# LayerNorm applied on ScalarE, modulation as two 512-column operations on VectorE, and a new order of steps, in a two-layer transformer kernel

### What does this kernel compute?

```python
ga = (2 * (ga >= 0) - 1) * jnp.maximum(jnp.abs(ga), 0.25)      # gb likewise
h = _layernorm(x, axis=-1) * (1 + ca) + sa
x = x + ga * attention0(h)      # LayerNorm with gamma, beta; linear attention, 4 heads; + h
h = _layernorm(x, axis=-1) * (1 + cb) + sb
x = x + gb * moe0(h)            # top 2 of 8 experts, gelu, then a LayerNorm of (out + h)
...                             # new sa, ca, ga, sb, cb, gb for layer 1
h = _layernorm(x, axis=-1) * (1 + ca) + sa
x = x + ga * attention1(h)      # softmax attention
h = _layernorm(x, axis=-1) * (1 + cb) + sb
x = x + gb * moe1(h)            # top 2 of 8 experts plus the mean of 2 shared experts
```

### Which lines change?

A LayerNorm is now applied by ScalarE as x * rstd + shift, with both per token; GpSimd makes the shift (minus mean times rstd) with two more small operations. The modulation is one product and one sum on VectorE over all 512 columns of a group. The high half of the split of h (`high_h`) moves from VectorE to ScalarE. `gate_rows` is cut into several steps. `down`, `keep_y`, `turn_x`, `turned_x`, `shared_cols`, `shared_turn` and `shared_add` have no fixed places any more but stand in PLAN, which is new throughout.

```diff
@@ PLAN, the part ahead of the first expert unit, its end
-            "split_lo 8, next_weights 7, route_top 0 0, route_tanh 0 0, split_hi 9, split_hi 10, "
-            "route_weights 0 0, next_rows 0, rank 0 0, split_lo 9, next_weights 8, x_rows 0 0, x_rows 0 1, "
-            "split_lo 10, next_weights 9, place 0 0, next_weights 10, load_eid_act 0 0, invert 0 0, "
-            "load_eid 0 0, split_hi 11, indices 0 0, x_gblb 0 0, x_stats 0 2, gather 0 0 0, split_hi 12, "
+        "split_h 0 0, turn_h 0 1, high_h 0 1, split_lo 7, logits 0 0, copy_h 0 1, split_h 0 1, logits 0 1, "
+        "route_top 0 0, route_tanh 0 0, route_weights 0 0, rank 0 0, x_rows 0 0, x_rows 0 1, place 0 0, "
+        "load_eid_act 0 0, invert 0 0, load_eid 0 0, indices 0 0, x_gblb 0 0, next_weights 5, gather 0 0 0, "
+        "next_weights 6, next_weights 7, next_rows 0, x_gblb 0 1, x_stats 0 2, gather 0 0 1, x_stats 0 3, "
...
@@ whole_program
+                for name, *args in plan.get(u, ()):
+                    if name in ("down", "keep_y"):
+                        unit_call(name, *args)
+                    else:
+                        do(name, *args)
@@ ScalarE
+            def normed(o, src, p):
+                for t in range(TT):
+                    last = S.activation(o[:, t, :], src[:, t, :], ACT.Identity, bias=shift[p][:, t:t + 1], scale=rstd[p][:, t:t + 1])
+                return last
+
+            def x_hat(l, g):
+                act.wait_ge(sem("x_rstd"), nth(l, g))
+                normed(h_tok[g % 2], X[:, tiles(g), :], g % 2).then_inc(sem("x_hat"), 1)
+
+            def normalise(l, g):
+                p = g % 2
+                act.wait_ge(sem("x_rstd" if l else "h_rstd"), nth(l, g))
+                normed(hn[p], X[:, tiles(g), :] if l else h_tok[p], p).then_inc(sem("hn"), 1)
+
+            def x2_hat(l, g):
+                act.wait_ge(sem("x2_rstd"), nth(l, g))
+                normed(hn[g % 2], X[:, tiles(g), :], g % 2).then_inc(sem("x2_hat"), 1)
+
+            def z_hat(l, g):
+                z = yg[:, g % 2, 0, :, :]
+                act.wait_ge(sem("z_rstd"), nth(l, g))
+                normed(z, z, g % 2).then_inc(sem("z_hat"), 1)
+
+            def high_h(l, g):
+                act.wait_ge(sem("h2_tok"), nth(l, g))
...
+                S.activation(hsplit[:, g // 2, in_half(g), 0:D], hn[g % 2][:, :, :], ACT.Copy).then_inc(sem("h2_high"), 1)
@@ VectorE
-            def modulate(l, g, o, scale, shift, done):
-                p = g % 2
-                for t in range(TT):
-                    last = V.scalar_tensor_tensor(out=o[:, t:t + 1, :], in0=X[:, g * TT + t:g * TT + t + 1, :],
-                                                  scalar=mv[p][:, t, 0:1], in1=row(l, g, scale, t),
-                                                  op0=ALU.subtract, op1=ALU.mult)
-                link(last)
-                for t in range(TT):
-                    last = V.scalar_tensor_tensor(out=o[:, t:t + 1, :], in0=o[:, t:t + 1, :], scalar=rstd[p][:, t:t + 1],
-                                                  in1=row(l, g, shift, t), op0=ALU.mult, op1=ALU.add)
-                last.then_inc(sem(done), 1)
+            def modulate(l, g, h, scale, shift, done):
+                h = by_batch(h)
+                link(V.tensor_tensor(h, h, rowg(l, g, scale), ALU.mult))
+                V.tensor_tensor(h, h, rowg(l, g, shift), ALU.add).then_inc(sem(done), 1)
@@ add_ffn, layer 0
-                    for t in range(TT):
-                        last = V.scalar_tensor_tensor(out=z[:, t:t + 1, :], in0=z[:, t:t + 1, :], scalar=mv[p][:, t, 0:1],
-                                                      in1=row(l, g, "gblw", t), op0=ALU.subtract, op1=ALU.mult)
-                    link(last)
-                    for t in range(TT):
-                        last = V.scalar_tensor_tensor(out=X[:, g * TT + t, :], in0=z[:, t, :], scalar=rstd[p][:, t:t + 1],
-                                                      in1=X[:, g * TT + t, :], op0=ALU.mult, op1=ALU.add)
-                    last.then_inc(sem("x_ffn"), 1)
+                    link(V.tensor_tensor(by_batch(z), by_batch(z), rowg(l, g, "gblw"), ALU.mult))
+                    V.tensor_tensor(X[:, tiles(g), :], z, X[:, tiles(g), :], ALU.add).then_inc(sem("x_ffn"), 1)
@@ GpSimd, rstd_of
+                        O.tensor_tensor(shift[p][:, :], mv[p][:, :, 0], minus1[:, :], ALU.mult).then_inc(sem("pool_chain"), 1)
+                        chain[0] += 1
                         link(O.tensor_tensor(veps[p][:, :], mv[p][:, :, 1], eps[:, which, :], ALU.add))
-                        O.tensor_tensor(rstd[p][:, :], veps[p][:, :], neghalf[:, :], ALU.pow).then_inc(sem(name + "_rstd"), 1)
+                        link(O.tensor_tensor(rstd[p][:, :], veps[p][:, :], neghalf[:, :], ALU.pow))
+                        O.tensor_tensor(shift[p][:, :], shift[p][:, :], rstd[p][:, :], ALU.mult).then_inc(sem(name + "_rstd"), 1)
```

More of the change, by code:

```diff
@@ L361, in build @@
         rstd = [sb(f"rstd{p}", [P, TT]) for p in range(2)]
+        shift = [sb(f"shift{p}", [P, TT]) for p in range(2)]
+        minus1 = sb("minus1", [P, TT])
         hn = [sb(f"hn{p}", [P, TT, D]) for p in range(2)]
@@ L560, in do, with unit_call @@
                     steps[name](*args)
+            def unit_call(name, u):
+                kind = "_" + units[u][0] if name == "down" else ""
+                do(name + kind, u, *units[u][1:])
             plan = {}
-            for u, place, calls in PLAN:
-                plan[(u, place)] = [(name, *map(int, args)) for name, *args in (c.split() for c in calls.split(", "))]
-            def at(u, place):
-                for call in plan.get((u, place), ()):
-                    do(*call)
-            do("setup")
-            last = len(units)
-            for u in range(min(u for u, _ in plan), max(u for u, _ in plan) + 1):
-                if 0 <= u + 2 < last and units[u + 2][0] == "block" and starts_chunk(units[u + 2][3]):
-                    do("turn_x", *units[u + 2][1:])
-                    do("turned_x", *units[u + 2][1:])
-                at(u, 0)
-                if 0 <= u < last:
+            for u, calls in PLAN:
+                plan[u] = [(name, *map(int, args)) for name, *args in (c.split() for c in calls.split(", "))]
+            do("setup")
+            for u in range(min(plan), max(plan) + 1):
+                if 0 <= u < len(units):
                     do("up_" + units[u][0], u, *units[u][1:])
                     do("gelu_" + units[u][0], u, *units[u][1:])
-                at(u, 1)
-                if 0 <= u - 2 < last:
-                    what = units[u - 2]
-                    do("down_" + what[0], u - 2, *what[1:])
-                    if what[0] == "block" and ends_chunk(what[3]):
-                        do("keep_y", u - 2, *what[1:])
-                    elif what[0] == "shared" and what[2] == NSH * FC - 1:
-                        do("shared_cols", u - 2, what[1])
-                at(u, 2)
-                if 0 <= u - 4 < last and units[u - 4][0] == "shared" and units[u - 4][2] == NSH * FC - 1:
-                    do("shared_turn", units[u - 4][1])
-                    do("shared_add", units[u - 4][1])
-                at(u, 3)
+                for name, *args in plan.get(u, ()):
[3 more added lines that the diff above has]
+                        do(name, *args)
             do("finish")
@@ L1021, in split_hi @@
                 S.activation(w1[:, n, 0, :], stage[:, n % STG, :], ACT.Copy, scale=WSCALE).then_inc(sem("w1_hi"), 1)
+            def normed(o, src, p):
[18 more added lines that the diff above has]
+                act.wait_ge(sem("h2_tok"), nth(l, g))
+                if l:
+                    act.wait_ge(sem(f"x_rows0{g // 2}"), 32)
+                else:
+                    act.wait_ge(sem(f"rows_out{g // 2}"), 16)
+                S.activation(hsplit[:, g // 2, in_half(g), 0:D], hn[g % 2][:, :, :], ACT.Copy).then_inc(sem("h2_high"), 1)
             def turned_hn(l, g):
@@ L1127, in _ @@
             whole_program({
-                "setup": setup, "b2_high": b2_high, "late_sa": late_sa, "split_hi": split_hi, "turned_hn": turned_hn, "exp_keys": exp_keys, "copy_v": copy_v,
+                "setup": setup, "b2_high": b2_high, "late_sa": late_sa, "split_hi": split_hi, "x_hat": x_hat, "normalise": normalise, "x2_hat": x2_hat, "z_hat": z_hat, "high_h": high_h,
+                "turned_hn": turned_hn, "exp_keys": exp_keys, "copy_v": copy_v,
                 "copy_e": copy_e, "copy_h": copy_h, "route_tanh": route_tanh, "low0": low_bands(0), "low1": low_bands(1),
@@ L1156, in rows_from, with gate_copy @@
                 V.tensor_copy(rows[:, h, 2:4, 1, :], src[:, :, 0, :]).then_inc(sem("ca_made"), 1)
-            def gates(l):
+            def gate_copy(l):
                 dve.wait_ge(sem("mod_ready"), l + 1)
+                if l:
+                    dve.wait_ge(sem("mod_cols"), 1)
                 for k in range(2):
@@ L1162, in gates, with gate_sign @@
```

(79 more changed lines are left out.)

### What did one profiled run look like?

The page is one execution under the profiler, slowest core; times in us unless marked ns, Lnnn a source line. Parts: engine busy times, 40 slices in busy tenths (PEclk is TensorE's granted clock), DMA queues, the critical chain, the costliest instruction groups (busy, mean ns, idle before and its releaser), DMA issues.

```text
span 422.6 us, 9851 instructions
## 1 busy us (share of the span) xinstructions
PE 332.4 (79%) x2994; PEld 275.8 (65%) x2994; DVE 254.5 (60%) x965; ACT 204.6 (48%) x565; POOL 224.8 (53%) x259
## 2 busy tenths in 40 slices
PE   6476410489996938899999988999998988999950
PEld 3155310479995928778998434598998856888830
DVE  3999997977986206964278898433996125121113
ACT  2224311386552423586965445568554544665620
POOL 7110204874877577877045267705376677673350
PEclk9769655599997886999999999899999999999995
DMA  8783166253165115113000421201023136221014
GB/s 230 288 300 95 57 185 201 62 166 101 39 191 131 36 55 148 35 42 56 3 26 27 131 64 27 52 8 29 20 56 86 40 92 167 48 52 30 29 42 149
DMA packets 28112, 37.97 MB, mean 90 GB/s; under 512 B 4520, under 2 KB 17288, under 8 KB 28064
## 3 DMA queue, kind: packets, MB, share of 16 engines
q1 hardware_dynamic: 22176, 25.18, 19.1%
q0 software_dynamic: 5888, 12.16, 12.2%
HBM read 28.08 MB, written 9.25 MB: 88 GB/s over the span
## 4 chain that ended last, share of the span: by engine, by line
PE 49%; POOL 16%; DVE 14%; DMA 9%; issue 8%; ACT 2%; SPq 0%; POOLq 0%; ACTq 0%; DVEq 0%
PE pY L697 18%; PE pH L697 14%; PE pA L697 13%; POOL ytok L1620 7%; POOL xrow L1612 6%; DMA xrow<-xtok,x_at 6%; POOL rstd L1573 2%; DMA xtok<-hrow 2%; PE pT L911 2%; DVE ysb L1498 2%; DVE st L1146 1%; PE pA L701 1%; ACT g L1109 1%; DMA yg<-ytok 1%; DVE hn L1240 1%
## 5 line engine op out<-in xcount | busy, mean ns | idle before, releaser
L1109 ACT ACTIVATE g<-pH,vecs 128x128 f32<-128x128 f32 x368 | 105.1, 372 | 93.7 <-PE pH L697 93.5
L1620 POOL DMA_INDIRECT ytok<-ysb,y_at x92 | 93.9, 1020 | 81.8 <-DVE ysb L1498 58.8
L1612 POOL DMA_INDIRECT xrow<-xtok,x_at x92 | 92.3, 1003 | 61.5 <-issue 25.4
L697 PE MATMUL pY<-w,g 128*128 x736 | 105.5, 288 | 7.1 <-DVE ysb L1498 3.6
L697 PEld LDWEIGHTS pY<-w,g 128*128 128x128 f32 x736 | 94.5, 198 | 12.5 <-issue 8.9
L697 PE MATMUL pH<-xsT,w 128*128 128x128 f16 x1104 | 83.0, 228 | 0.3 <-ACT g L1109 0.2
L697 PEld LDWEIGHTS pH<-xsT,w 128*128 x1104 | 72.1, 103 | 6.0 <-issue 4.1
L1498 DVE TENSOR_SCALAR ysb<-pY,wt 128x128 f32<-128x128 f32 x92 | 26.3, 344 | 54.5 <-PE pY L697 54.5
L911 PE MATMUL pT<-ident,xrow 128*128 128x128 f16 x184 | 16.5, 234 | 30.5 <-DMA xrow<-xtok,x_at 30.1
L911 PEld LDWEIGHTS pT<-ident,xrow 128*128 128x128 f16 x184 | 12.4, 104 | 34.7 <-DMA xrow<-xtok,x_at 32.6
L1117 ACT ACTIVATE g<-pH,vecs 128x512 f32<-128x512 f32 x32 | 22.0, 688 | 26.1 <-PE pH L697 24.3
(11 more groups left out here) (213 smaller groups left out, 540.6 us busy)
## 6 DMA issues: line engine op xcount, KB each, us to landing
stage<-in_w SPq DMA_DIRECT2D x18, 256.0 KB, 3.1
w<-in_w SPq DMA_DIRECT2D x18, 256.0 KB, 7.0
yg<-ytok SPq DMA_DIRECT2D x16, 256.0 KB, 3.9
rows<-rows_dram SPq DMA_DIRECT2D x2, 1536.0 KB, 8.2
rows<-rows_dram SPq DMA_DIRECT2D x2, 1280.0 KB, 6.4
xtok<-hrow SPq DMA_DIRECT2D x8, 260.0 KB, 7.5
xrow<-xtok,x_at POOLq DMA_INDIRECT x92
ytok<-ysb,y_at POOLq DMA_INDIRECT x92
```

Source lines behind the costliest of these rows:

```text
L697: return nc.tensor.matmul(o, w, x, start=start, stop=stop)
L1109: last = S.activation(tc(g32[:, u % GR, :], c), tc(pH[u % 2], c), ACT.Gelu, bias=vecs[:, bass.ds(e * FC + b1(l * NE, c), 1)], scale=1.0 / ...
L1612: O.indirect_dma_start(out=xrow[:, ck % 2 * CH + PLACE[i], :], out_offset=None, in_=xtok[l][h], in_offset=bass.IndirectOffsetOnAxis(ap=x_a ...
L1620: O.indirect_dma_start(out=ytok[l][h], out_offset=bass.IndirectOffsetOnAxis(ap=y_at[:, h, i:i + 1], axis=0), in_=ysb[:, ck % 2 * CH + PLAC ...
```

### How long did it take before?

| | |
|---|---|
| median of 3 runs | 423.65 us |
| the profiled execution | 424.36 us, span 422.6 us |
| TensorE, matmul | 332.4 us (79%) |
| VectorE | 254.5 us (60%) |
| GpSimd | 224.8 us (53%) |
| ScalarE | 204.6 us (48%) |

### What happened to the run time?

The edit cost 2.5% of the run time.

The changed kernel took 434.73 us (median of 10 runs, 432.83 to 436.34) beside 423.9 us for the kernel before: a ratio of 1.0254, 95% interval 1.0218 to 1.0291. It is 11 us slower, where 8 us faster had been predicted.

A forecast was written before the change was run, and what follows sets the result against it. VectorE was taken to bound the opening, later TensorE (49%) and GpSimd (16%) the chain. Sum: 423.7 - 6.8 - 2 - 2 + 3.5 + 2 - 3 = 415.4 us, 80% range 405 to 425.

The forecast's parts named there:

- The gain in the opening: Opening: modulations, normalise and high-half cast take 3.4 us less VectorE time per group, 6.8 us for two groups.
- What bounds the opening: Opening, up to half 0's routed rows: VectorE is the limit, its chain almost unbroken until 57 us.
- weight splits: Opening: three splits of 0.66 us each move behind the routing, counted as 2 us of gain.
- The hand-offs: Opening: LayerNorms passing GpSimd, ScalarE, VectorE; two alternating groups hide about half, so 3.5 us charged.
- the 6.8 us: Opening: VectorE work saved for its two groups at 3.4 us each, all taken as on the chain.
- ScalarE's steps: Each LayerNorm: four ScalarE steps at 0.29 us, 1.15 us in all.
- GpSimd's later extra work: After the opening: 0.6 us extra, 24 times, is 14 us, of which 2 us were put on the chain.
- The row store: End of the opening: modulation-row reload issued after the 9.02 us store, not before; 2 us of gain.
- The new order: Half changes: lighter VectorE and steps placed one by one give perhaps 3 us back.
- The way to the other side: Normalises waiting for GpSimd's root hold back gelus, then TensorE; about twenty waits of 0.7 us make 415 into 429.

The follow-up runs named there:

- old_from90: The changed kernel with every step from unit 90 on where the kernel before had it; 433.65 us, ratio 1.0225.
- downs_from90: The kernel before with only down, keep_y and shared_cols from unit 90 on moved to the changed kernel's places; 435.01 us, ratio 1.0194.
- norm_only: The kernel before, its order kept, with only the LayerNorms applied as in the change; 459.46 us, ratio 1.0806.
- oldln_old_from30: The kernel with the new order and the old LayerNorms, put back to the old order from unit 30 on; 431.61 us, ratio 1.0084.
- oldln_old_from50: The kernel with the new order and the old LayerNorms, put back to the old order from unit 50 on; 429.83 us, ratio 1.0097.
- down_fixed_tail: The changed kernel with down, keep_y and the shared_cols, shared_turn and shared_add steps at their old places from unit 86 on; 442.24 us, ratio 1.0395.
- down_fixed27: The changed kernel with down, keep_y and the shared_cols, shared_turn and shared_add steps at their old places from unit 27 on; 469.18 us, ratio 1.1042.

### Why was the prediction wrong?

A unit below is one up-projection, gelu and down-projection, of a block of 128 tokens (92 units) or of a part of a shared expert's work (32). The opening is what runs before the first. A group is 512 tokens, and the opening works on two.

The main cause of the outcome is the new order of the steps: alone, with the LayerNorms of before, it made the kernel 1.6% slower (432.75 us beside 425.24), where the sum had counted on a gain. The gain in the opening, the largest term of the sum, did not come either.

**What bounds the opening: right for before, wrong for after.** The step was that VectorE fills the opening, so that 3.4 us of work taken off it for each of two groups, and 2 us of weight splits, come off the time. The work did go: between 8 and 58 us VectorE was busy for 47.8 us before and 38.9 after. Windows of that stretch, first the kernel before, then after (length; busy us of PE, PEld, DVE, ACT, POOL; granted clock; DMA):

```profile
8.00:58.00 50.00, 28.35 (x142) 20.27 (x140) 47.79 (x202) 16.21 (x36) 8.28 (x18) 0.74 0.54 185
```

```profile
8.00:58.00 50.00, 27.52 (x125) 20.05 (x123) 38.92 (x156) 23.63 (x56) 11.39 (x30) 0.69 0.49 170
```

The time did not follow. The list of rows for the gathers (which fetch each block's tokens) was ready at 65.9 us before and at 67.5 after, and the first gather left at 69.1 and 68.0. In seven traces of kernels with the new order the first gather left between 67.5 and 70.4 us whichever LayerNorms they had; in three with the old order and the old LayerNorms, between 69.1 and 70.1. The first block's gelu did end 5.0 us earlier (78.3 in place of 83.3), but in the new order it did so with the old LayerNorms too (78.3), so that isn't their doing, and by unit 18 nothing was left of it (135.0 and 134.8). This step failed: 8.8 us of work were subtracted from a chain that stopped being one of VectorE's work as soon as that work was gone.

**The hand-offs: charged 3.5 us for the opening, which was too little.** A hand-off is the passing of a LayerNorm from one engine to the next. The chain of waits over the second LayerNorm of the opening, in the kernel before:

```profile
44.55 0.58 DVE w L1225
45.13 1.06 DVE hn L1240 x4
...
46.48 0.87 DVE hn L1245 x3
...
49.63 1.12 PE pA L701 x4
```

and in the kernel after:

```profile
44.16 0.20 POOL shift L1500
44.36 0.16 POOL veps L1502
44.59 1.02 POOL rstd L1503
45.68 0.21 POOL shift L1504
45.89 0.60 POOL shift L1500
46.49 0.61 POOL veps L1502
47.17 1.02 POOL rstd L1503
48.26 0.21 POOL shift L1504
...
48.89 1.26 ACT hn L944 x3
50.17 0.70 DVE hn L1196
50.89 0.70 DVE hn L1197
51.64 1.12 PE pA L620 x4
```

Before, VectorE goes from a weight split straight into modulating, with the root long there, and TensorE's transpose starts 7.4 us after the statistics began (42.2 to 49.6). After, GpSimd works off both groups in series for 4.3 us, ScalarE follows, then VectorE: 8.75 us (42.9 to 51.6). Not all of that is the LayerNorm's: the new order puts three weight splits of VectorE into this gap (1.8 us) in place of one (0.6), and with the old LayerNorms in the new order the same way took 8.64 us. Against that the new LayerNorm takes 0.1 us longer, where 1.8 us of gain had been counted for its two modulations. So the hand-offs of this one LayerNorm of three ate 1.9 us, over half of what had been charged for the whole opening. Over the whole opening they ate all of the 6.8 us: in the new order the list of rows was ready at 67.1 to 69.5 us with the old LayerNorms (three traces) and at 67.5 to 69.9 with the new ones (four). Two groups side by side did not hide the hand-off here: both queued on GpSimd, which worked on them from 44.16 to 48.47 us. TensorE's mean granted clock between 8 and 58 us was 0.69 in place of 0.74, but 0.72 and 0.73 in other executions of the new order.

**ScalarE's steps were mis-sized.** They were priced like gelu, at 0.29 us each. With a scale and a bias per token they measured 0.41 us of busy time each (19.8 us over 48, 0.50 us from start to end), 1.65 us for a group in place of 1.15. The two VectorE operations were sized rightly (0.69 and 0.70 us), and so were the two on GpSimd (0.25 and 0.26 us). Of GpSimd's later extra work (14 us counted, 2 of them put on the chain) 11 us of busy time were measured over the kernel; what of it reached the kernel's time was tried by no run.

**The row store: it landed sooner, as said, and the gain was small.** The reload of the modulation rows was moved behind the store of the rows to be gathered; no run moved the reload alone. The stores of the two groups landed after 4.2 and 4.9 us in place of 8.5 and 9.0, and the gathers then waited for their list of rows instead. With 1.1 us, the first gather gained less than the 2 us that had been counted.

**The new order: counted, with the lighter VectorE at the half changes, as 3 us of gain, and it is the main cause of the loss.** With the new order and the old LayerNorms the kernel took 432.75 us beside 425.24, ratio 1.0162; the whole change stands at 1.0254. Nearly two thirds of the loss is the order, and the new LayerNorms bring roughly 0.9%. This term is the larger error of the sum: 3 us of gain counted, some 7 us of loss measured. The prediction had not looked at what the new list does to the expert units, which make up most of the time. Before, the down-projection of a unit runs exactly two units behind its up-projection. In the new list it runs in the same entry for 11 of 124 units, one entry behind for 23, two for 32, three for 43 and four for 15. Hence up-projections that follow directly on one another, and gelus that wait for a down-projection to free one of three buffers (28.0 us of ScalarE's waits on blocks and 12.3 on the units of the shared experts; before, 1.8 us in all). In the last stretch, where no LayerNorm runs, the 24 units 97 to 120 took 45.3 us in place of 40.9; with the steps put back there 40.9 again; with nothing but the down-projections of the kernel before moved to their new places, 45.6. What this is worth on the whole kernel is less: the new last stretch put into the kernel before cost 0.34% (-0.02 to 0.69), since its first units and its end are faster. The other part of the order's cost arises ahead of unit 90: in the trace with the new order and the old LayerNorms unit 90 ended 5.6 us late, and 3.3 of these were lost in units 30 to 48, between which layer 1's attention runs (60.0 us in place of 56.7). Two kernels with the old LayerNorms, in the new order up to a point and in the old one behind it, were meant to place it: with the old order from unit 50 on the ratio was 1.0097, from unit 30 on 1.0084. But their traces are only 1.4 and 2.4 us late at unit 48, and lose 2.8 us each in units 90 to 96, where their order is that of the kernel before: TensorE waits 3.3 and 3.0 us for gathered rows in place of 1.8, and its mean granted clock there is 0.89 in place of 1.00. So these ratios do not show what the order costs in the first units. Which steps ahead of unit 90 cost it is open, and whether the mechanism is the same wasn't tried.

**The way to the other side: half right.** It was that a ScalarE step waiting for GpSimd's root holds back the gelus behind it and then TensorE. Such waits exist: 10.4 us in 7 waits ahead of the steps that write `hn`. But with the new LayerNorms in the old order the kernel took 459.5 us, 8.1% more, and there ScalarE waited only 7.7 us ahead of the same steps, while TensorE waited 33 us for ScalarE and VectorE to deliver what it transposes, against 15 us before. The length of the way counted more than gelus held back. In the new order the steps stand far enough apart for most of this to vanish; in exchange the expert units run slower. That the order was bought with the one and paid with the other fits all the runs, but is argued and not shown.

**The clock does not separate the two kernels.** The mean granted clock was 0.894 before and 0.896 after, and units 96 to 120 ran at 1.00 in both. It does weigh in single stretches of the mixed kernels, as in units 90 to 96 above.

### What carries over to other kernels?

In this opening 8.9 us of work came off the fullest engine (VectorE, 47.8 to 38.9 us between 8 and 58 us), and the list of rows was ready 1.6 us later (67.5 in place of 65.9): lay the hand-offs of the new way end to end, with both groups queued on the smallest engine, and compare that length with the old one before you subtract any busy time. When a change also brings a new order of steps, price the order by itself: look at what stands between two steps of the main loop, here the down-projection between two up-projections, because there 0.18 us were lost on every unit, on average, without a wait in the profile. And an exchange of parts of an order is itself a change: two of the four such kernels here lost about 2 us at their seam, where the two orders meet, and two lost 2.8 us in a stretch far behind it that had not been changed, about half of it in a wait that was 1.2 to 1.5 us longer, while the mean granted clock was 0.89 in place of 1.00. So read every stretch, with its granted clock, as well as the kernel's time.

### What did the runs show of the hardware?

In units 96 to 120 the block up-projections with six or seven register instructions among their matmuls took longer than the others; this is read from the records of the traces, and no run varied the register instructions alone. The kernel picks the weights of a block by an expert number in a register, at 8 different places of the weights for an up-projection and 5 for a down-projection, and TensorE's queue shows 13 register instructions for a block (1196 for 92 blocks). They come mostly 124 ns apart (650 of 1195 distances in the kernel before, 709 after), and only 31 and 23 distances are shorter, all but one in each kernel 123 ns. The records of the up-projection of a block that follows directly on a shared one, in the kernel after (start us, length ns; a few of them):

```
394.472  46  FUSED_REGOPS
394.567  96  LDWEIGHTS pH
394.573 228  MATMUL pH
394.596  46  FUSED_REGOPS
394.691  95  LDWEIGHTS pH
394.706  98  LDWEIGHTS pH
394.720  46  FUSED_REGOPS
394.815  95  LDWEIGHTS pH
```

Seven weight loads of this up-projection start 95 ns after the start of a register instruction (three of them above, the last at 395.312 us). In the kernel before the weight loads at 381.26 us and after follow each other every 56 ns, and eight register instructions stand ahead of them, during the down-projection (380.30 to 381.22 us, 124 ns apart or more). In units 96 to 120, all at a granted clock of 1.00, the first and the last of the 12 matmuls of an up-projection start this far apart (old_from90 has the old order there):

| kernel | 16 block up-projections, register instructions between first and last matmul | first to last matmul |
|---|---|---|
| before, and old_from90 | 16 with one to five | 0.61 us each |
| after | 9 with none to five | 0.61 us each |
| after | 7 with six or seven | 0.81 to 1.00 us |
| downs_from90 | 10 with none to five | 0.61 us each |
| downs_from90 | 6 with six or seven | 0.87 to 1.00 us |

That TensorE waits there for the register instructions is the author's reading; the records show only that the two go together. The estimate that goes with it: 8 register instructions at 124 ns are 0.99 us, and 13 for an up- and a down-projection are 1.61 us, against about 1.68 us of matmuls in the kernel before (381.31 to 382.99), so a head start, once lost, could hardly be made good. The mean distance of two matmuls within an up-projection was 56 ns before and 68 ns after; over the 16 that makes 2.1 of the 4.4 us, and the other 2.3 us were not traced to a cause. The timeline of such an up-projection has no wait in it, only busy TensorE (1.23 us for the 12 matmuls at 394.31 us, 0.83 at 381.31). Of the idle time ahead of these weight loads the L616 PEld row puts 18.4 of 26.3 us down to "issue", L697's 4.1 of 6.0.

In the kernel after, GpSimd's small operations on 4 values a partition took 0.19 to 0.65 us each from start to end (means of 0.22 to 0.26), the root 1.05, and ScalarE's with scale and bias per token 0.41 us of busy time, where a gelu of the same size from PSUM with a bias alone takes 0.28 us (104.4 over 368). Whether the second operand or the source makes the difference was not tried.

Near the end of the one wait for gathered rows in units 90 to 96, TensorE's granted clock went to 0.50 for 3.4 us in the five kernels in which that wait was 2.7 to 3.5 us (old_from90 2.7, norm_only 2.9, oldln_old_from30 3.0, oldln_old_from50 3.3, downs_from90 3.5; the stretch begins between 0.6 us before the wait's end and 0.3 us after it), and stayed at 1.00 over these units in the kernels before (1.8 us) and after (1.0 us); of two others, with 2.1 us (down_fixed_tail) and 2.2 us (down_fixed27), it fell in the first and not in the second. No run varied the wait alone.
